# Turning x by DMA transposes, and the heads bank by bank, in a one-core token-attention-expert layer

## The chip, the cores and the metric

The kernel runs on one core of a Trainium2 chip. The metric is the device time of one launch, in microseconds; lower is better. A time is the median of three runs, and the trace is one further execution taken by the hardware profiler. TensorE (PE) does matmuls and transposes into PSUM, VectorE (DVE) and ScalarE (ACT) copy PSUM out and do the elementwise work, GpSimd (POOL) does elementwise work on SBUF, and SyncE (SP) issues DMAs.

## The reference

Eight sequences of 256 tokens, 192 channels. A first layer (tok) embeds the tokens, adds positions, runs one attention and a small MLP with a norm over the whole sequence. A second adds a causal attention of 12 heads of 16 channels on row-normed x, a third an expert layer with a non-causal attention on row-normed x:

```python
h = _L0_tok_ref(x, L0_tok_emb, ...)
h = h + _L0_attn_ref(_layernorm(h, axis=-1), W_qkv, W_proj)
h = h + _L0_ffn_ref(_layernorm(h, axis=-1), w_router, gamma1, ...)
# both attentions, per head:
qkv = x @ W_qkv.T                       # causal; the expert layer has w1 in its place
att = einsum('bhqd,bhkd->bhqk', q, k) * HEAD_DIM ** -0.5
out = einsum('bhqk,bhkd->bhqd', softmax(att), v)
# the expert layer: 4 experts, each takes its 128 best tokens by router score
gate, idx = top_k(swapaxes(probs, 1, 2), cap)
```

## The kernel before, in words

Three phases follow each other, each a software pipeline over the eight sequences written out by hand: `pipeline` calls a step with the sequences that stand in its stages (`soon`, `new`, `mid`, `back`, `last`), four steps written out ahead, a loop of two steps per turn, and a tail. Each engine has its own program for a step, in a fixed order, and waits on semaphores counted per sequence. The phases are called here the tok phase, the causal phase and the expert phase.

Both attentions work in float16 halves: a value is a high half plus a low half. For a sequence, x of 256 tokens lies in `XS[s]` as two token tiles of 128 rows and 512 columns (high and low halves side by side), staged by `stage_halves` on POOL (in the causal phase) or by `stage_masked` (in the expert phase; DVE does it for sequence 0, POOL for the rest). The signal `xc` says that it is complete. The products need it with channels on the partitions, `xT[s]`. So `x_transposes` on PE (line 1233) turns it by eight transposes into PSUM bank 0, once the maxima of the sequence before are done with that bank, and `soon_x` on ACT (line 578, tile `xT`) copies the 1024 columns to SBUF. `front_product` then makes the queries, keys and values (m = 0, 1, 2); for m = 0 it waits for that copy.

Queries and keys are split into `QS[s]` (lines 923, 914 on DVE, 644 on ACT) and turned by `front_T` on PE (line 1271, 24 transposes): six blocks of queries and then six of keys, over banks 0 to 2. One signal, `qkT`, follows the last. DVE copies banks 0 and 1 to `QT[s]` in one instruction (`queries`, line 939, 2048 columns), ACT copies bank 2 (`front_keys`, line 656). The first scores, `front_s1`, wait for both; DVE takes their maxima (line 948) chunk by chunk. With the maxima in place PE turns the queries once more (`front_rT`, line 1271 with 12 transposes), DVE copies them (`requeries`, line 952), and the next step computes the second scores (`mid_s2`), exponentials on ACT (line 665) and, in the causal phase, the cut of the mask on POOL (line 495). PE ends a step with the transposes of the raw heads (`mid_tokens`, line 1342), DVE normalises them (lines 959, 962), PE turns them once more (line 1143).

In the causal phase DVE computes row statistics (line 846 is the last instruction of a set) ahead of `queries`. Line 319 is the last staging instruction of `XS`.

Of the kernel before, what the change touches and what calls it, by code (L numbers as in the profile page):

```python
# [76 lines left out]
def build(nc, d):  # L77
    with ExitStack() as ctx:
# [177 lines left out]
        def head_signals(loop, chunks1, chunks2, own):  # L256
            names = {
                "bn": 1, "ag": 1, "ve": 1, "rs": 3, "x": 1, "xh": 1, "xc": 1, "xT": 1, "xTs": 1,
                "qq": 1, "hq": 1, "qk": 1, "v": 1, "hi": 1, "lo": 1, "vs": 1,
                "qkT": 1, "qTs": 1, "kTs": 1, "s1": chunks1, "max": chunks1,  # L260
# [15 lines left out]
        stored = [sig(f"stored{s}", 8) for s in range(2)]  # L276
        carriers = sem("carriers")
# [50 lines left out]
        def stage_masked(eng, on, n, s):  # L328
# [5 lines left out]
            eng.wait_ge(S["xT"].sem, S["xT"].freed(n))  # L334
# [44 lines left out]
        def _(sp):  # L379
# [19 lines left out]

            sp.wait_ge(B_["o"].sem, B_["o"].done(SEQS - 2))  # L400
# [16 lines left out]
        def _(pool):  # L417
# [24 lines left out]
            def stage(n, s):  # L442
                S = B_
                settle(pool)
                pool.wait_ge(S["x"].sem, S["x"].done(n))
                pool.wait_ge(S["xT"].sem, S["xT"].freed(n))
                stage_halves(pool, nc.gpsimd, S, n, s, tiles(X, n))
# [94 lines left out]
            pool.wait_ge(t_sig, routed)  # L542
            pool.wait_ge(C_["xc"].sem, C_["xc"].done(0))
# [30 lines left out]
        def _(act):  # L574
# [58 lines left out]
            tok_end = pipeline(act, tok_step, 5, late={2: high_halves, 3: lambda: folded(2, W12, 7, DIM),  # L633
                                                       SEQS + 2: lambda: soon_x(B_, 0, 0, B_["v"])})
# [18 lines left out]
            def front_keys(S, n, s):  # L653
# [22 lines left out]
            def causal_step(soon, new, mid, back, last):  # L676
# [13 lines left out]
                if new:  # L690
                    front_keys(S, *new)
# [14 lines left out]
                if soon and not first(soon):  # L706
                    soon_x(S, *soon, S["v"])
# [32 lines left out]
            def ffn_step(soon, new, mid):  # L740
# [11 lines left out]
                if new:  # L752
                    front_keys(S, *new)
# [17 lines left out]
                if soon:  # L771
                    soon_x(S, *soon, S["hm"])
# [7 lines left out]
        def _(dve):  # L780
# [845 lines left out]
```

## Time and profile before

| | |
|---|---|
| median of 3 runs | 546.52 us (545.37 to 547.12) |
| the profiled execution | 544.36 us |
| its span, first to last instruction | 542.5 us |
| PE busy | 436.6 us (80%) |
| DVE busy | 332.6 us (61%) |
| ACT busy | 282.3 us (52%) |
| POOL busy | 223.8 us (41%) |

The tok phase ends near 139 us, the causal phase runs from there to about 322, the expert phase to the end. In the steady part a causal step takes 17.3 us (its first product starts at 243.72 and again at 261.05) and an expert step 22.4 us. A busy share is an average over all of these; what a change is worth is read in the stage where it acts: which wait ends last there. The profiled execution is about 2.2 us below the median of the timed runs, so differences are worked out on the trace and then added to the median.

### The profile page before, as it was taken

The numbers are of one execution on the slowest core, as the hardware profiler recorded it, in microseconds if no ns is written. First come the engines' busy times: TensorE is split into PE (matmuls) and PEld (weight loads), VectorE is DVE, ScalarE is ACT, GpSimd is POOL, SyncE is SP. The second block draws the span as 40 slices with busy tenths as digits, with TensorE's granted clock in tenths as the row PEclk, the third lists the DMA queues.
The fourth block names the chain that finished last, engine by engine and source line by source line (L and its number), as shares of the span: only waits on it lengthen the run. The fifth ranks groups of instructions, "written<-read, shape, count | busy, mean of one in ns | idle before, by whom it ended". The sixth has DMA issues, their size and how long they took to land.

```text
span 542.5 us, 11447 instructions
## 1 busy us (share of the span) xinstructions
PE 436.6 (80%) x4248; PEld 325.4 (60%) x4248; DVE 332.6 (61%) x727; ACT 282.3 (52%) x420; POOL 223.8 (41%) x345
## 2 busy tenths in 40 slices
PE   0889888876548799999998822688999999999895
PEld 0767777765435457766675512464586775867654
DVE  4004588686355677888887665869866564664601
ACT  0022355452226367557664642166957759577580
POOL 3711155365442553466544563304235153421323
PEclk9999899795575999999999655779999999999989
DMA  4903000000000000000004000000000000000000
GB/s 166 355 24 117 2 0 2 0 0 0 1 0 2 1 2 1 2 2 0 0 0 155 1 1 1 0 1 1 2 1 17 16 2 15 15 0 16 1 16 31
DMA packets 6174, 13.14 MB, mean 24 GB/s; under 512 B 915, under 2 KB 5109, under 8 KB 5493
## 3 DMA queue, kind: packets, MB, share of 16 engines
q1 hardware_dynamic: 5364, 11.02, 5.9%
q0 software_dynamic: 768, 1.57, 0.9%
q8 instruction: 26, 0.43, 0.3%
q14 instruction: 16, 0.12, 0.1%
HBM read 11.02 MB, written 1.57 MB: 23 GB/s over the span
## 4 chain that ended last, share of the span: by engine, by line
PE 58%; DVE 14%; ACT 9%; issue 9%; POOL 7%; DMA 1%; POOLq 0%; DVEq 0%; ACTq 0%
PE PS L1110 45%; PE PS L1271 6%; ACT PT L665 4%; PE PS L1143 3%; DVE QS L948 3%; POOL X L421 2%; PE PS L1342 2%; DVE QT L939 1%; PE PS L1233 1%; POOL PT L495 1%; ACT QS L644 1%; DMA X<-in_emb,idx 1%; DVE QS L914 1%; DVE bs L813 1%; POOL rstd L429 1%
## 5 line engine op out<-in xcount | busy, mean ns | idle before, releaser
L948 DVE TENSOR_REDUCE QS<-PS 128x4 f16<-128x1024 f32 (+2 forms) x88 | 100.1, 1178 | 37.0 <-PE PS L1110 35.9
L665 ACT ACTIVATE PT<-PS 128x1024 f32<-128x1024 f32 (+1 forms) x88 | 84.3, 994 | 23.8 <-PE PS L1110 23.7
L1110 PE MATMUL PS<-QT 64*128 64x256 f16 (+1 forms) x768 | 64.4, 268 | 14.6 <-ACT PT L665 6.5
L568 POOL TENSOR_TENSOR fold<-H,fold 128x512 f16<-128x512 f32 x24 | 27.2, 1162 | 88.6 <-ACT H L767 88.6
L1110 PEld LDWEIGHTS PS<-QT 64*128 64x128 f16 x768 | 24.9, 95 | 52.1 <-issue 23.2
L1110 PE MATMUL PS<-PT,VA 128*32 128x256 f32 (+1 forms) x768 | 50.6, 372 | 3.5 <-POOL PT L495 3.3
L1271 PE MATMUL PS<-ident,QS 128*128 128x128 f16 x576 | 40.1, 228 | 9.6 <-DVE QS L914 8.1
L429 POOL TENSOR_TENSOR rstd<-rv,half_neg 128x2 f32<-128x2 f32 x24 | 16.9, 703 | 72.3 <-DVE rv L846 71.7
L1271 PEld LDWEIGHTS PS<-ident,QS 128*128 128x128 f16 x576 | 35.6, 102 | 13.4 <-ACT QS L644 8.7
L578 ACT COPY xT<-PS 128x1024 f16<-128x1024 f16 x16 | 16.1, 1009 | 44.0 <-PE PS L1233 44.0
L495 POOL TENSOR_SCALAR_AFFINE_SELECT PT<-PT 128x1536 f32<-128x1536 f32 x16 | 24.9, 1553 | 28.7 <-ACT PT L665 28.2
L578 ACT COPY PT<-PS 97x512 f32<-97x512 f32 x24 | 14.1, 586 | 42.8 <-PE PS L1143 33.2
L1110 PEld LDWEIGHTS PS<-PT,VA 128*32 128x32 f32 x768 | 19.9, 112 | 22.3 <-issue 12.0
L1110 PE MATMUL PS<-xT,w 128*128 128x256 f16 (+1 forms) x240 | 30.2, 279 | 2.0 <-ACT PT L665 2.0
L1110 PE MATMUL PS<-PT 128*128 128x192 f32 (+2 forms) x128 | 28.5, 368 | 2.5 <-DVE PT L871 2.3
L1110 PE MATMUL PS<-wqkv,xT 128*128 128x192 f16 x240 | 26.2, 269 | 3.1 <-ACT xT L578 3.1
L939 DVE COPY QT<-PS 128x2048 f16<-128x2048 f16 x16 | 19.5, 1220 | 14.7 <-PE PS L1271 13.4
L1110 PEld LDWEIGHTS PS<-xT,w 128*128 128x128 f16 (+1 forms) x240 | 22.5, 99 | 9.3 <-ACT PT L665 4.0
L1110 PE MATMUL PS<-w,xT 128*128 128x192 f16 (+1 forms) x240 | 26.5, 272 | 1.6 <-DVE QT L952 1.6
L1110 PE MATMUL PS<-fold 128*97 128x192 f32 (+1 forms) x72 | 15.5, 376 | 15.0 <-DMA fold<-in_fold_l 13.2
L1110 PEld LDWEIGHTS PS<-wqkv,xT 128*128 128x128 f16 x240 | 22.0, 107 | 6.9 <-issue 6.5
L1110 PEld LDWEIGHTS PS<-PT 128*128 128x128 f32 (+2 forms) x128 | 23.2, 198 | 4.7 <-DVE PT L871 3.4
(169 smaller groups left out, 946.1 us busy)
## 6 DMA issues: line engine op xcount, KB each, us to landing
fold<-in_fold_l SPq DMA_DIRECT2D x2, 1158.0 KB, 6.6
PT<-in_w SPq DMA_DIRECT2D x1, 2016.0 KB, 7.9
fold<-in_w SPq DMA_DIRECT2D x1, 1536.0 KB, 6.2
out<-h SPq DMA_DIRECT2D x8, 192.0 KB, 2.0
fold<-in_fold_r SPq DMA_DIRECT2D x1, 1152.0 KB
PT<-in_wqkv SPq DMA_DIRECT2D x1, 576.0 KB, 15.7
X<-in_emb,idx POOLq DMA_INDIRECT x16, 6.6
pos<-in_pos SPq DMA_DIRECT2D x1, 192.0 KB, 6.9
```

What stands on the lines that cost most here:

```text
L421: pool.indirect_dma_start(X[:, t, :], None, d["emb"], bass.IndirectOffsetOnAxis(ap=idx[:, t:t + 1], axis=0)).then_inc(rows_first if t < 2 ...
L429: nc.gpsimd.tensor_tensor(out, var, half_neg[:, 0:var.shape[1]], ALU.pow).then_inc(sig_out.sem, 1)
L495: nc.gpsimd.affine_select(out=v, in_=v, compare_op=ALU.is_ge, fill=zero, base=0, pattern=[[0, HEADS], [1, P]], channel_multiplier=-1).then ...
L568: nc.gpsimd.tensor_tensor(hidl[s][:, ks], hidf[:, ks], hidh[s][:, ks], ALU.subtract).then_inc(S["hl"].sem, 1)
L578: nc.scalar.copy(dst, src).then_inc(made.sem, 1)
L665: nc.scalar.activation(dst, pair_view(6 - 2 * (k % 2), nh // 2, w), ACT.Exp, scale=SCALE).then_inc(S["exp"].sem, 1)
L939: nc.vector.tensor_copy(QT[s][:, 0:8, :].rearrange("p a b -> p (a b)"), bank(0, 2).bitcast(F16)).then_inc(S["qTs"].sem, 1)
L948: nc.vector.tensor_reduce(dst, pair_view(2 * (k % 2), nh // 2, w), AX.X, ALU.max, negate=True).then_inc(S["max"].sem, 1)
L1110: return nc.tensor.matmul(out, l, r, start=start, stop=stop, skip_group_check=free)
L1143: i = nc.tensor.transpose(dst[0:width, c * TOKENS + h * P:c * TOKENS + (h + 1) * P], src[:, h, c * CH:c * CH + width], ident[:])
L1271: i = nc.tensor.transpose(dst[:, j * TOKENS + h * P:j * TOKENS + (h + 1) * P], QS[s][:, h, 2 * b:2 * b + 2, :].rearrange("p a b -> p (a b) ...
L1342: i = nc.tensor.transpose(bank(4 + h)[:, g * P:(g + 1) * P], OR[s][:, g, h * P:(h + 1) * P], ident[:])
```

## The change

Four things, in the same places of both attention phases.

1. `x_transposes` and `soon_x` are gone. SP issues two DMA transposes per sequence, one for each token tile, from `XS[s]` to `xT[s]`: 128 rows of 512 float16 become 128 partitions of 4 blocks of 128. SP waits for `xc` of that sequence and for the last reader of `xT[s]` (in the causal phase the values product of the sequence two before; in the expert phase its hidden products, `hm`). `front_product` waits until both have landed, and what waited for `xT` or `xTs` to reuse `XS` waits for the landing as well.
2. The order of `front_T` is turned round: bank g now holds the queries and keys of heads 4g to 4g+3, and each of the three banks has a signal of its own.
3. DVE copies banks 0 and 1 by two instructions of 1024 columns, each waiting for its own bank; ACT still copies bank 2 (the function has a new name), and waits for all three. The first scores wait for the two DVE copies; the second chunk waits for ACT's. `requeries` writes the same 1536 columns as three pieces.
4. The output stores leave their loop on SP and stand behind the transposes of the sequence four later; the load of `w1` stands behind all transposes of the causal phase.

On PE, a steady causal step around the end of the first scores (OR: raw heads, XS: x in halves, QS: queries and keys, ON: normalised heads); before:

```order
L1110 MATMUL PS<-QT 128x128 x4
L1143 MATMUL PS<-ident,x 96x128 x4
L1342 MATMUL PS<-ident,OR 128x128 x6
L1229 REGISTER_ALU
L1230 REGISTER_ALU
L1233 MATMUL PS<-ident,XS 128x128 x8
L1271 MATMUL PS<-ident,QS 128x128 x12
L1143 MATMUL PS<-ident,ON 96x128 x4
```

and after:

```order
L1122 MATMUL PS<-QT 128x128 x4
L1155 MATMUL PS<-ident,x 96x128 x4
L1349 MATMUL PS<-ident,OR 128x128 x6
L1316 REGISTER_ALU
L1274 MATMUL PS<-ident,QS 128x128 x12
L1155 MATMUL PS<-ident,ON 96x128 x4
```

The eight transposes of x between the raw heads and the second turn of the queries are gone; nothing else moved.

On PE, a steady expert step around its end (w2h, w2l, w2o: halves of the second layer's weights); before:

```order
L1342 MATMUL PS<-ident,OR 128x128 x6
L1110 MATMUL PS<-w2h,fold 128x192 x12
L1229 REGISTER_ALU
L1230 REGISTER_ALU
L1233 MATMUL PS<-ident,XS 128x128 x8
L1308 REGISTER_ALU
L1271 MATMUL PS<-ident,QS 128x128 x12
L1110 MATMUL PS<-w2l,fold 128x192 x6
L1110 MATMUL PS<-w2o,OT 128x192 x2
L1143 MATMUL PS<-ident,ON 96x128 x4
L1110 MATMUL PS<-w,xT 128x192 x10
```

and after:

```order
L1349 MATMUL PS<-ident,OR 128x128 x6
L1122 MATMUL PS<-w2h,fold 128x192 x12
L1316 REGISTER_ALU
L1274 MATMUL PS<-ident,QS 128x128 x12
L1122 MATMUL PS<-w2l,fold 128x192 x6
L1122 MATMUL PS<-w2o,OT 128x192 x2
L1155 MATMUL PS<-ident,ON 96x128 x4
L1243 ISA
L1122 MATMUL PS<-w,xT 128x192 x10
```

Here too only the transposes of x are gone; the next sequence's first product (`w,xT`), which waits for the landing, stands directly behind.

On SP, the queue from the last causal transposes into the expert phase, after the change, with what each row waits for (b: causal, c: expert; za: the output of a sequence is complete):

```order
L407 DMA_TRANSPOSE xT1<-XS1 128x4x128 [waits b_v,b_xc]
L407 DMA_TRANSPOSE xT1<-XS1 128x4x128
L413 DMA PT0<-in_w1 128x4032 [waits b_o]
L407 DMA_TRANSPOSE xT0<-XS0 128x4x128 [waits b_v,c_xc]
L407 DMA_TRANSPOSE xT0<-XS0 128x4x128
```

Before, SP's queue held only the loads ahead, the load of `w1` and the stores; two transposes now stand in it for each sequence.

The diff, cut to its core (the new row helpers of `front_s1` and `mid_s2` only follow the new order in `QT`):

```diff
+        b_x_landed = [sig(f"b_x_landed{s}", 16) for s in range(2)]
+        c_x_landed = [sig(f"c_x_landed{s}", 16) for s in range(2)]
...
+            def transpose_x(S, landed, n, s, used, count=None):
+                sp.wait_ge(S["xc"].sem, S["xc"].done(n))
+                sp.wait_ge(used.sem, count)
+                for h in range(HALVES):
+                    sp.dma_start_transpose(xT[s][:, :, h * P:(h + 1) * P], XS[s][:, h, :]).then_inc(landed[s].sem, 16)
+
+            for n in range(SEQS):
+                transpose_x(B_, b_x_landed, n, n % 2, B_["v"], B_["v"].freed(n))
...
-            with sp.Fori(0, SEQS // 2) as pair:
-                store(2 * pair, 0)
-                store(2 * pair + 1, 1)
+            for n in range(2):
+                transpose_x(C_, c_x_landed, n, n, B_["v"], B_["v"].done(SEQS - 2 + n))
+            for n in range(2, 4):
+                transpose_x(C_, c_x_landed, n, n % 2, C_["hm"], C_["hm"].freed(n))
+            for n in range(4, SEQS):
+                transpose_x(C_, c_x_landed, n, n % 2, C_["hm"], C_["hm"].freed(n))
+                store(n - 4, n % 2)
+            for n in range(SEQS - 4, SEQS):
+                store(n, n % 2)
...
-            def soon_x(S, n, s, used):
-                evac(xT[s][:].rearrange("p a b -> p (a b)"), bank(0).bitcast(F16), S["xT"], used, S["xTs"], n)
...
-                if soon and not first(soon):
-                    soon_x(S, *soon, S["v"])
...
-            def queries(S, n, s):
-                dve.wait_ge(S["qkT"].sem, S["qkT"].done(n))
+            def first_heads(S, n, s):
                 dve.wait_ge(S["s2"].sem, S["s2"].freed(n))
-                nc.vector.tensor_copy(QT[s][:, 0:8, :].rearrange("p a b -> p (a b)"),
-                                      bank(0, 2).bitcast(F16)).then_inc(S["qTs"].sem, 1)
+                for g in range(2):
+                    dve.wait_ge(S["qkT"].sem, S["qkT"].done(n, g + 1))
+                    nc.vector.tensor_copy(QT[s][:, 4 * g:4 * g + 4, :].rearrange("p a b -> p (a b)"),
+                                          bank(g).bitcast(F16)).then_inc(S["qTs"].sem, 1)
...
-                    pe.wait_ge(S["xTs"].sem, S["xTs"].done(n))
+                    landed = b_x_landed if S is B_ else c_x_landed
+                    pe.wait_ge(landed[s].sem, landed[s].done(n - s, 32))
...
-                slots_T(bank(0, 3).bitcast(F16), s, range(HEADS)).then_inc(S["qkT"].sem, 1)
+                for g in range(GROUPS):
+                    slots_T(bank(g).bitcast(F16), s, [2 * g, 2 * g + 1, HEADS // 2 + 2 * g, HEADS // 2 + 2 * g + 1]).then_inc(S["qkT"].sem, 1)
...
                     if k == 0:
                         pe.wait_ge(S["qTs"].sem, S["qTs"].done(n))
+                    if k == 1:
                         pe.wait_ge(S["kTs"].sem, S["kTs"].done(n))
...
-                if soon:
-                    x_transposes(S, *soon, 4)
```

## Rows read from the trace of the kernel before

**Rows 1.** Page: span; chain by engine; copies of xT (count, busy, mean ns, idle)

```profile
span 542.5 us, 11447 instructions
...
PE 58%; DVE 14%; ACT 9%; issue 9%; POOL 7%; DMA 1%; POOLq 0%; DVEq 0%; ACTq 0%
...
L578 ACT COPY xT<-PS 128x1024 f16<-128x1024 f16 x16 | 16.1, 1009 | 44.0 <-PE PS L1233 44.0
```

**Rows 2.** Timeline (start, length in us, engine, line, [idle, releaser]), tok to causal

```profile
120.15 0.44 POOL L319 TENSOR_TENSOR XS<-X,XS 128x128 f16<-128x128 f32 x1
...
138.83 0.42 PE L1110 MATMUL PS<-mv,mean_of 128*128 128x2 f32 x2
...
142.34 3.36 PE L1110 MATMUL PS<-wqkv,xT 128*128 128x192 f16 x20 [3.08 <-ACT xT L578]
...
155.56 2.72 PE L1271 MATMUL PS<-ident,QS 128*128 128x128 f16 x24 [3.71 <-DVE QS L914]
...
159.60 0.39 PE L1110 MATMUL PS<-maskb,identb 128*128 128x256 bf16 x2 [1.32 <-DVE QT L939]
```

**Rows 3.** Timeline, end of the first causal sequence

```profile
166.29 1.03 PE L1233 MATMUL PS<-ident,XS 128*128 128x128 f16 x8 [1.06 <-DVE QS L948]
...
167.11 1.49 PE L1271 MATMUL PS<-ident,QS 128*128 128x128 f16 x12
```

**Rows 4.** Timeline, causal to expert phase

```profile
330.48 0.28 DVE L319 TENSOR_TENSOR XS<-x,XS 128x128 f16<-128x128 f32 x1
...
331.82 0.18 DVE L984 TENSOR_TENSOR PR<-lexp,lsum 128x16 f32<-128x16 f32 x1
...
336.67 0.59 PE L1359 MATMUL PS<-ident,PR 128*8 128x128 f32 x2 [4.75 <-ACT xT L578]
...
337.06 5.01 PE L1110 MATMUL PS<-w,xT 128*128 128x192 f16 x30
...
342.17 1.81 PE L1271 MATMUL PS<-ident,QS 128*128 128x128 f16 x24
...
345.35 0.61 PE L1110 MATMUL PS<-QT 64*128 64x256 f16 x8 [1.37 <-DVE QT L939]
```

**Rows 5.** Timeline, one steady causal step

```profile
270.92 0.43 POOL L319 TENSOR_TENSOR XS<-X,XS 128x128 f16<-128x128 f16 x1
...
274.35 0.56 DVE L962 TENSOR_TENSOR ON<-PS,rsum 128x384 f32<-128x384 f32 x1
...
278.38 1.82 PE L1110 MATMUL PS<-wqkv,xT 128*128 128x192 f16 x20
...
282.68 1.09 DVE L846 TENSOR_SCALAR rv<-rv 128x2 f32<-128x2 f32 x1
...
283.68 1.21 DVE L939 COPY QT<-PS 128x2048 f16<-128x2048 f16 x1
...
284.95 0.11 PEld L1110 LDWEIGHTS PS<-maskb,identb 128*128 128x128 bf16 x2 [0.47 <-DVE QT L939]
```

**Rows 6.** Timeline, one steady expert step

```profile
432.44 2.37 PE L1110 MATMUL PS<-xT,w 128*128 128x256 f16 x20 [0.31 <-ACT PT L665]
...
443.42 0.61 PE L1233 MATMUL PS<-ident,XS 128*128 128x128 f16 x8
...
443.87 0.83 PE L1271 MATMUL PS<-ident,QS 128*128 128x128 f16 x12
...
446.15 0.99 PE L1110 MATMUL PS<-w,xT 128*128 128x192 f16 x10
```

**Rows 7.** Lines 939, 952: count, ns min/median/max, first and last start, shapes

```profile
L939 DVE COPY QT<-PS x16: 1211/1224/1226, 158.3 to 496.8; 128x2048 f16<-128x2048 f16 x16
...
L952 DVE COPY QT<-PS x16: 948/958/959, 168.6 to 511.5; 128x1536 f16<-128x1536 f16 x16
```

**Rows 8.** Page, DMA issues: transfer, queue, count, KB each, us to landing

```profile
out<-h SPq DMA_DIRECT2D x8, 192.0 KB, 2.0
...
X<-in_emb,idx POOLq DMA_INDIRECT x16, 6.6
```

More of the change, by code:

```diff
@@ L542, in _ @@
             pool.wait_ge(t_sig, routed)
+            pool.wait_ge(b_x_landed[1].sem, b_x_landed[1].done(SEQS - 2, 32))
             pool.wait_ge(C_["xc"].sem, C_["xc"].done(0))
@@ L951, in requeries @@
                 dve.wait_ge(S["rT"].sem, S["rT"].done(n))
[L952 to L953 removed]
+                nc.vector.tensor_copy(QT[s][:].rearrange("p (g a) b -> p g (a b)", g=GROUPS)[:, :, 0:2 * TOKENS],
+                                      bank(1, 2).bitcast(F16)[:, 0:HEADS // 2 * TOKENS].rearrange("p (g c) -> p g c", g=GROUPS)).then_inc(S["rTs"].sem, 1)
             def normalise(S, n, s):
@@ L1064, in _ @@
             dve.wait_ge(C_["bt"].sem, C_["bt"].done(0))
-            dve.wait_ge(B_["xT"].sem, B_["xT"].done(SEQS - 1))
+            dve.wait_ge(b_x_landed[0].sem, b_x_landed[0].done(SEQS - 2, 32))
             stage_masked(dve, nc.vector, 0, 0)
@@ L1224, in tok_step @@
                     mm(bank(4 * s + 2)[:, 0:2], mean_of[:], mv[s][:]).then_inc(a_st.sem, 1)
-            def x_transposes(S, n, s, last_even):
-                pe.wait_ge(S["max"].sem, S["max"].done(n - 1, last_even + 1))
-                pe.wait_ge(S["xc"].sem, S["xc"].done(n))
-                for k in range(4):
-                    for h in range(HALVES):
-                        i = nc.tensor.transpose(bank(0).bitcast(F16)[:, k * TOKENS + h * P:k * TOKENS + (h + 1) * P],
-                                                XS[s][:, h, k * P:(k + 1) * P], ident16[:])
-                i.then_inc(S["xT"].sem, 1)
             def front_product(S, n, s, W, col, passes, m):
                 if m == 0:
-                    pe.wait_ge(S["xTs"].sem, S["xTs"].done(n))
+                    landed = b_x_landed if S is B_ else c_x_landed
+                    pe.wait_ge(landed[s].sem, landed[s].done(n - s, 32))
                     pe.wait_ge(S["rTs"].sem, S["rTs"].done(n - 1))
@@ L1301, in front_s1 @@
                         h = h0 + j
-                        i = mm(bank(pair + j % 2)[:, j // 2 * w:(j // 2 + 1) * w], head_rows(QT[s], h)[:, h // 2, half * P:(half + 1) * P],
-                               head_rows(QT[s], h)[:, HEADS // 2 + h // 2, 0:w], start=(not causal and j < 2), stop=(j >= nh - 2), free=True)
+                        i = mm(bank(pair + j % 2)[:, j // 2 * w:(j // 2 + 1) * w], query_rows(s, h)[:, half * P:(half + 1) * P], key_rows(s, h)[:, 0:w], start=(not causal and j < 2), stop=(j >= nh - 2), free=True)
                     i.then_inc(S["s1"].sem, 1)
@@ L1321, in mid_s2 @@
                         h = h0 + j
-                        i = mm(bank(pair + j % 2)[:, j // 2 * w:(j // 2 + 1) * w], head_rows(QT[s], h)[:, HEADS // 2 + h // 2, kt * P:(kt + 1) * P],
-                               head_rows(QT[s], h)[:, h // 2, TOKENS - w:TOKENS], start=(j < 2), stop=(j >= nh - 2), free=True)
+                        i = mm(bank(pair + j % 2)[:, j // 2 * w:(j // 2 + 1) * w], key_rows(s, h)[:, kt * P:(kt + 1) * P], query_rows(s, h)[:, TOKENS - w:TOKENS], start=(j < 2), stop=(j >= nh - 2), free=True)
                     i.then_inc(S["s2"].sem, 1)
@@ L1431, in causal_step @@
                     mid_tokens(S, *mid)
-                if soon and not first(soon):
-                    x_transposes(S, *soon, 4)
                 if new:
@@ L1544, in second_choice_rows @@
             def second_choice_rows():
-                pe.wait_ge(C_["xTs"].sem, C_["xTs"].done(0))
+                pe.wait_ge(B_["max"].sem, B_["max"].done(SEQS - 1))
                 choice_rows(1)
```

35 lines of the change are left out of this document (15 added, 20 removed).

## The prediction

> **What bounds the kernel now.** I read the page first, then the chain of waits, then the timeline at five places where the change acts. The page says that no engine is full over the 542.5 us span and that the chain that ended last runs 58% on PE, 14% on DVE and only 9% on ACT [rows 1]. So work taken from ACT is worth little by itself: the sixteen copies of xT cost ACT 16.1 us, and 44.0 us of ACT's idle time stand in front of them [rows 1]. What counts is whether a removed instruction stood in a place where PE, or what PE waits for, was the last to arrive. The reader is to see three kinds of place. At the starts of the two attention phases PE stands idle until ACT's copy of xT is done: 3.08 us ahead of the first causal product and 4.75 us ahead of the expert phase's router rows, behind which the first expert product is queued [rows 2, 4]. In a steady causal step a chain through DVE decides: normalise, the copy of the turned heads (line 939), maxima [rows 5]. At the end of a steady expert step PE works without a gap, one instruction behind the other [rows 6].
>
> **The change part by part.** All differences are worked out on the profiled execution (544.36 us, 1.9 us around its span), which is 2.2 us below the median of 546.52; I add them to the median.
>
> *The unknown: how late a pair of DMA transposes lands.* Nothing in the trace shows one. Call T the time from the end of staging (or from the freeing of xT) to the landing of both. Nearest by source and queue is the output store, 192 KB out of SBUF through SP's queue, 2.0 us; each transpose moves 128 KB [rows 8]. Side by side T would be 2.0. One behind the other it would be 4.0, which I take, because the second stands behind the first in the same queue. The other end is the gather with its small rows, 6.6 us for one, 13.2 for two in a row [rows 8]. What T may be without harm: in a steady causal step staging ends at 270.92 + 0.43 = 271.35 and the product of that sequence starts at 278.38, so 7.0 us [rows 5]. In the expert phase POOL stages a step ahead, and SP waits instead for the last hidden product of the sequence two before, at 432.44 + 2.37 = 434.81; the product stands at 446.15, so 11.3 us, 10.9 once PE comes earlier [rows 6]. With T = 4.0 both are covered by PE's own work in between.
>
> *Start of the causal phase.* XS of sequence 0 is staged by 120.15 + 0.44 = 120.59, so with any T in my bounds xT is there by 134 [rows 2]. PE is free at 138.83 + 0.42 = 139.25 and waits until 142.34 for ACT, whose program put the copy behind other work. Late next is PE itself: 3.1 us earlier. The MLP product of the last tok sequence and the statistics behind it follow in PE's order and move with it.
>
> *Heads by bank, first sequence of each phase.* The 24 transposes of the first causal sequence run from 155.56 to 158.28, and the first scores start at 159.60 after DVE's copy [rows 2]. Sixteen are done at 155.56 + 16/24 of 2.72 = 157.37. A copy of 1024 columns is not in the trace; from 1.22 us for 2048 and 0.96 for 1536 a line gives 0.70 us [rows 7]. The second copy can end at 158.07, when PE still turns the third bank; so the scores start at 158.3, 1.3 us earlier. In the expert phase the 24 run 342.17 to 343.98 and the scores start at 345.35 [rows 4]; two copies behind the first bank and DVE's routing rounds in between put the second copy's end near 344.3: 1.0 us earlier.
>
> *Transposes of x between the first maxima and the second turn.* For sequence 1 they sit on the chain: the second turn starts 167.11 instead of 166.29, so 0.8 us go [rows 3]. In the steady causal steps they do not count: behind them PE waits for DVE's normalise (274.35 + 0.56) whatever it did before [rows 5]. In the expert steps they do: 443.42 to 443.87, 0.45 us with PE busy on both sides [rows 6]. Five steps have this shape (sequences 3 to 7): 2.25 us. In the first ones PE waits there for DVE's maxima, and I count nothing.
>
> *Two copies instead of one in the steady causal steps.* Here the bank-wise signal brings nothing. DVE is held in line 846, 1.09 us from 282.68, and starts the copy at 283.68, when all 24 transposes are done; PE's masked first scores then wait for the copy [rows 5]. Two copies of 0.70 are 1.40 against 1.22: +0.18 us, in six steps (sequences 2 to 7) +1.1. Bounds: nothing, if the second starts while the first drains, and +0.25 a step at most, where the wait between them shows. In the expert steps the first scores stand behind other PE work, and the longer copy is covered by it.
>
> *Start of the expert phase.* Staging of sequence 0 ends at 330.76, the router rows could be turned from 332.0 (end of line 984), and the product, 0.4 us behind them, starts at 337.06, because both wait for ACT's copy [rows 4]. After the change the product waits for the landing: 330.76 + 4.0 = 334.8, so 2.3 us earlier. With T = 2.0 it is 4.3, with T = 7.0 it is 0.7 later than now.
>
> *Queue order.* The w1 load moves behind the causal transposes and each store behind the transposes of the sequence four later. Both waited for events that come after those transposes are issued, or have a whole step of slack before their buffer is used again; I count nothing.
>
> Sum: -3.1 - 1.3 - 0.8 + 1.1 - 2.3 - 1.0 - 2.25 = -9.65 us. The profiled execution would be 534.7 and the median 536.9.
>
> **Rivals.**
>
> *The transposes land late (slower).* If T exceeds 7.0, PE waits for it ahead of the first product of each of six causal sequences, and again at the start of the expert phase: about 7 us for each us of T. At T = 7.0 the sum is -9.65 + 3.0 = -6.65, so it turns at T = 8.0. In the middle between that and 13.2, at 10.6, it is 6 x 3.6 + 4.3 - 2.25 - 5.1 (the terms that do not depend on T) = +18.5: 565. At 13.2 the expert steps wait as well, by 434.81 + 13.2 - 446.15 = 1.9 each, and it is 595. For it speaks that the staged halves are read in short runs like the gather's; against it that the store, from SBUF and in SP's queue too, is three times as fast [rows 8].
>
> The Trainium skill speaks for this rival: in "VectorE: DVE Perf Modes", section "The three transpose paths", it gives 1309 ns for one 128x128 block on the DMA path against 390 ns on TensorE, and in its section "Rules for kernel authors" it advises TensorE where the result may lie in PSUM. Eight blocks one after another would be an estimate of T = 10.5 and 564 us. Two overlapping transfers of four blocks each would by the same figure be about 5.2, and the forecast would hold. No row here shows a DMA transpose, so the trace does not decide.
>
> *The earlier starts are taken back.* Behind each start stand chains over POOL, ACT and DVE that I followed only by their order. If another of them ends as late as now, the terms of the two starts and of the first sequences (3.1, 1.3, 0.8, 2.3, 1.0) go, and +1.1 - 2.25 = -1.15 remain: 545.4, no change. Against it: the waits ahead of these places name ACT's copy and DVE's copy, both of which go or come earlier [rows 2, 4].
>
> *The transposes run side by side (T = 2.0).* Then the expert phase starts 2.0 us earlier still: 534.9.
>
> **How the numbers follow.** A difference below 0.3% (1.6 us) counts as none, about what a measurement of this kernel can tell. Forecast, T up to 7 with the starts earlier, 0.67 (its own range is 534.5 to 540, from T = 2.0 and T = 7.0), of which side by side is 0.15; starts taken back 0.10; late landing 0.19; T between 7 and 8, still faster, 0.04. Faster: 0.67 + 0.04 = 0.71; no change 0.10; slower 0.19. The range for 8 in 10 takes in part of the late landing: from 533, a little below T = 2.0 with the smaller copy cost, to 558, which is T near 9.6.
>
> **What would show it.** The landing of the DMA transposes after their issue is the first row to read. Right: no PE idle time named after xT in the causal steps, the first causal product near 139.3, the first expert product about 2 us sooner after its staging than now, expert steps 0.45 us shorter, causal steps 0.1 to 0.2 longer with two copies of about 0.70 between line 846 and the masked scores. Wrong: causal steps longer by a us or more with PE waiting for xT (T over 7), or expert steps of the same length as now, which would say that something else than PE closes them.

## The result, and the profile after

The kernel after takes 532.57 us (median of 4 executions, 531.13 to 533.28), the kernel before beside it 545.94 us: a ratio of 0.976, interval 0.973 to 0.980. Run again beside the last experiments it took 534.17 against 546.29, the same ratio (0.972 to 0.979). The profiled execution took 532.78 us, 531.0 of it the span: 11.5 us less than before. The medians lie 13.4 apart, because the profiled execution of before was 1.6 us under the median it has here, and that of after was at its own. The working is judged on the 11.5.

The page of after, span and chain by engine [rows 1]:

```profile
span 531.0 us, 11193 instructions
...
PE 57%; DVE 16%; issue 9%; ACT 9%; POOL 5%; DMA 2%; POOLq 0%; ACTq 0%; DVEq 0%; SPq 0%
...
xT<-XS SPq DMA_TRANSPOSE x32, 2.5
```

The chain looks much as before; the sixteen copies of xT are gone, and the new row is the 32 DMA transposes, landing 2.5 us after issue in the median. The reader sees little here; the places tell more. Timeline from the tok phase to the first causal scores (start, length, engine, line; idle and releaser in brackets), the same places as [rows 2] and, last, [rows 3]:

```profile
139.07 0.42 PE L1122 MATMUL PS<-mv,mean_of 128*128 128x2 f32 x2
139.35 2.92 PE L1122 MATMUL PS<-wqkv,xT 128*128 128x192 f16 x20
142.10 1.50 PE L1122 MATMUL PS<-W,PT 96*128 96x192 f32 x8
...
150.91 2.72 PE L1274 MATMUL PS<-ident,QS 128*128 128x128 f16 x24 [3.71 <-DVE QS L925]
153.56 0.61 PE L1122 MATMUL PS<-maskb,identb 128*128 128x256 bf16 x2
...
160.03 0.84 PE L1274 MATMUL PS<-ident,QS 128*128 128x128 f16 x12 [1.12 <-DVE QS L960]
```

The product starts with no idle behind the statistics, and the scores (153.56) follow the turned heads at once; no gap waits for xT or for DVE's copy any more. What the forecast did not have is in the lengths: the second product here, W on PT, takes 1.50 us. Before it took

```profile
145.49 2.82 PE L1110 MATMUL PS<-W,PT 96*128 96x192 f32 x8
```

and the granted clock of these stretches says why (stretch; its length; PE busy, PEld busy, DVE, ACT, POOL; then the granted clock, DMA share, GB/s). Before:

```profile
142.00:145.00 3.00, 2.67 (x17) 2.49 (x18) 0.48 (x1) 0.08 (x1) 2.33 (x4) 0.50 0.00 0
145.00:148.00 3.00, 3.00 (x13) 2.76 (x10) 0.00 (x0) 0.00 (x0) 0.22 (x1) 0.50 0.02 5
```

and after:

```profile
139.00:142.00 3.00, 3.00 (x23) 2.87 (x22) 0.60 (x4) 1.57 (x3) 2.55 (x7) 0.56 0.00 0
142.00:145.00 3.00, 1.60 (x12) 1.30 (x9) 1.29 (x3) 0.49 (x1) 2.33 (x4) 1.00 0.27 55
```

Before, PE came to the product out of 3.08 us of idle time and worked through it at the lower of its two levels (0.50 is 1.2 GHz); after, it came out of work, and the clock rose to 1.00 (2.4 GHz) within the product.

The start of the expert phase, as [rows 4]:

```profile
323.90 0.28 DVE L321 TENSOR_TENSOR XS<-x,XS 128x128 f16<-128x128 f32 x1
324.21 2.50 SPq L407 DMA_TRANSPOSE xT<-XS  x2
...
328.04 4.94 PE L1122 MATMUL PS<-w,xT 128*128 128x192 f16 x30 [1.90 <-DMA xT<-XS]
333.13 1.50 PE L1274 MATMUL PS<-ident,QS 128*128 128x128 f16 x24 [0.15 <-DVE QS L925]
335.22 0.91 PE L1122 MATMUL PS<-QT 64*128 64x256 f16 x8 [0.59 <-DVE QT L951]
```

Staging ends at 324.18 and the product starts at 328.04: T is 3.9 us (4.0 forecast). A steady causal step, as [rows 5], and the copies, as [rows 7] (count; ns min/median/max; first and last start; shapes):

```profile
263.93 0.43 POOL L321 TENSOR_TENSOR XS<-X,XS 128x128 f16<-128x128 f16 x1
...
271.47 1.82 PE L1122 MATMUL PS<-wqkv,xT 128*128 128x192 f16 x20
...
276.77 1.28 DVE L951 COPY QT<-PS 128x1024 f16<-128x1024 f16 x2
```

```profile
L951 DVE COPY QT<-PS x32: 672/680/692, 152.0 to 485.5; 128x1024 f16<-128x1024 f16 x32
```

From 264.36 to 271.47 there are 7.1 us for a landing of 3.8, and nothing waits for xT. Two copies of 0.68 us take 1.28 together; the second starts 0.60 us behind the first. (The pair lands 3.7 to 5.2 us after its first issue over the sixteen sequences; all of these are covered but that of the expert start.)

The account on the traces. The marks are the statistics' matmul ahead of the first product, the first turn of the heads, DVE's copy of the turned queries (line 952, after: 964) of the first and last causal and of the first and last expert sequence, and the end. Before they stand at 138.83, 155.56, 168.64, 292.16, 354.23, 511.48 and 542.5, after at 139.07, 150.91, 160.91, 285.31, 344.10, 500.58 and 531.0.

| stretch | before | after | difference | forecast |
|---|---|---|---|---|
| up to the statistics | 138.83 | 139.07 | +0.24 | 0 |
| A: to the first turn | 16.73 | 11.84 | -4.89 | -3.1 |
| B: to the first causal copy of turned queries | 13.08 | 10.00 | -3.08 | -1.3 - 0.8 |
| C: the seven others of the causal phase | 123.52 | 124.40 | +0.88 | +1.1 |
| D: to the first expert copy | 62.07 | 58.79 | -3.28 | -2.3 - 1.0 |
| E: the seven others of the expert phase | 157.25 | 156.48 | -0.77 | -2.25 |
| F: to the end | 31.02 | 30.42 | -0.60 | 0 |
| sum | 542.5 | 531.0 | -11.50 | -9.65 |

C and D came as worked out. A and B brought 2.8 us more than forecast, and E 1.5 less. The experiments ask why; their stretches A to F are read with the same marks.

One execution is not the kernel, though. Up to the first turn, eleven profiled kernels below and here have the same causal start by DMA: seven have 11.84 to 11.87 us in A, four 12.91 to 12.93. The kernel after itself, run once more, is one of the four: A 12.92, B 10.01, C 124.39, D 58.79, E 156.48, a span of 532.4, which is 10.1 under before and not 11.5. Of before there is one trace. The part up to the statistics, in which no edit but the last one's fillers gives PE other work, took from 135.0 to 140.7 us.

### The profile page after: what moved, and what is told of

The parts are those of the page before. It is cut to its first block, busy times and chain, and to the rows that moved or that the text cites. A ratio compares the mean times of both kernels' runs of the same rounds, so it can differ in the third digit from the quotient of the medians.

```text
span 531.0 us, 11193 instructions
## 1 busy us (share of the span) xinstructions
PE 423.6 (80%) x4112; PEld 315.1 (59%) x4120; DVE 332.9 (63%) x743; ACT 266.4 (50%) x404; POOL 223.8 (42%) x345
## 3 DMA queue, kind: packets, MB, share of 16 engines
q1 hardware_dynamic: 22772, 15.22, 10.5%
## 4 chain that ended last, share of the span: by engine, by line
PE 57%; DVE 16%; issue 9%; ACT 9%; POOL 5%; DMA 2%; POOLq 0%; ACTq 0%; DVEq 0%; SPq 0%
PE PS L1122 45%; PE PS L1274 6%; ACT PT L680 4%; DVE QS L960 4%; PE PS L1155 4%; POOL X L439 2%; PE PS L1349 2%; DVE QT L951 2%; DVE QS L925 1%; ACT QS L659 1%; DMA X<-in_emb,idx 1%; DVE ON L974 1%; DVE bs L824 1%; DVE top L1007 1%; POOL PT L490 1%
## 5 line engine op out<-in xcount | busy, mean ns | idle before, releaser
L597 ACT COPY OT<-PS 96x512 f32<-96x512 f32 x16 | 9.3, 581 | 60.6 <-PE PS L1155 60.6
L1122 PEld LDWEIGHTS PS<-w,xT 128*128 128x128 f16 (+1 forms) x240 | 23.4, 110 | 6.7 <-issue 3.7
L1122 PE MATMUL PS<-fold 128*97 128x192 f32 (+1 forms) x72 | 14.4, 357 | 15.0 <-DMA fold<-in_fold_l 12.2
L925 DVE SCALAR_TENSOR_TENSOR QS<-PS,QS 128x192 f16<-128x192 f32 x64 | 19.8, 352 | 9.9 <-ACT QS L659 8.7
L686 ACT COPY OR<-PS 128x768 f32<-128x768 f32 x16 | 12.6, 790 | 25.7 <-PE PS L1122 25.7
```

Of the source, the lines that this page charges most:

```text
L597: nc.scalar.copy(dst, src).then_inc(made.sem, 1)
L686: nc.scalar.copy(OR[s][:].rearrange("p a b -> p (a b)"), bank(4, 2)[:, 0:GROUPS * TOKENS]).then_inc(S["or"].sem, 1)
L925: return nc.vector.scalar_tensor_tensor(q[:, :, slot * HD:(slot + 1) * HD], v, 1 / WS, q[:, :, 0:HD], ALU.mult, ALU.subtract)
L1122: return nc.tensor.matmul(out, l, r, start=start, stop=stop, skip_group_check=free)
```

## The experiments

### The start of the causal phase: wait or clock

Two kernels start from the kernel before. In one only the first causal sequence is turned by DMA:

```diff
+            sp.wait_ge(B_["xc"].sem, B_["xc"].done(0))
+            for h in range(HALVES):
+                sp.dma_start_transpose(xT[0][:, :, h * P:(h + 1) * P], XS[0][:, h, :]).then_inc(x0_landed, 16)
...
```

> The kernel before, with x of the first causal sequence alone turned by the two DMA transposes; everything else is as before. Theory A (the wait and TensorE's clock together): the first product starts at 139.3 instead of 142.3, the granted clock between 139 and 145 is well above the 0.50 of before, the 20 matmuls take about 2.9 us instead of 3.36 and the MLP product 1.5 instead of 2.8, so the first turn of the heads starts near 151 (155.56 before: -4.6); span near 537.9, time about 4.6 us under the kernel before, near 541.3. Theory B (the wait alone): the product is 3.1 us earlier and as long as before, the first turn starts near 152.5, time about 3.1 us under the kernel before, near 542.8. Theory C (another chain closes the start): the product is earlier, but the turn starts at 155.6 as before, no change.

In the other the wait stays, and PE fills it with work that nobody uses:

```diff
+                for _ in range(24):
+                    nc.tensor.transpose(bank(1).bitcast(F16)[:, 0:P], ident16[:], ident16[:])
                 for m in range(2):
                     front_product(B_, 0, 0, *W_B, m)
```

> The kernel before, with 24 transposes of a constant matrix (their result is overwritten) on TensorE in the gap of 3.08 us ahead of the first causal product; the product still waits for ScalarE's copy. Theory A (clock): the product starts at 142.3 as before, but behind a busy TensorE, at a granted clock above 0.50; the 20 matmuls and the MLP product take 1 to 2 us less together, the first turn of the heads starts 1 to 2 us earlier than 155.56; time 1 to 2.5 us under the kernel before (about 544). Theory B (the wait alone): durations and all later starts as before, time 545.9, or a little over it if the 24 end after the copy.

Measured: 539.78 us with the DMA (ratio to before 0.990, 0.987 to 0.993), 542.42 with the filler (0.996, 0.993 to 0.999); before was 545.36. The first kernel's timeline, then the second's:

```profile
140.35 0.42 PE L1117 MATMUL PS<-mv,mean_of 128*128 128x2 f32 x2
140.64 2.84 PE L1117 MATMUL PS<-wqkv,xT 128*128 128x192 f16 x20
143.31 1.50 PE L1117 MATMUL PS<-W,PT 96*128 96x192 f32 x8
...
152.21 2.72 PE L1278 MATMUL PS<-ident,QS 128*128 128x128 f16 x24 [3.72 <-DVE QS L921]
```

```profile
140.34 0.42 PE L1110 MATMUL PS<-mv,mean_of 128*128 128x2 f32 x2
140.63 2.72 PE L1259 MATMUL PS<-ident 128*128 128x128 f16 x24
143.65 2.40 PE L1110 MATMUL PS<-wqkv,xT 128*128 128x192 f16 x20 [0.30 <-ACT xT L578]
145.88 1.50 PE L1110 MATMUL PS<-W,PT 96*128 96x192 f32 x8
...
154.63 2.72 PE L1273 MATMUL PS<-ident,QS 128*128 128x128 f16 x24 [3.71 <-DVE QS L914]
```

Stretch A is 11.86 us with the DMA alone, as in the full change (11.84), and 14.29 with the filler, 2.44 under the 16.73 of before, although the product still waits for ACT and starts 3.31 us behind the statistics' matmul (before 3.51). Its 20 matmuls take 2.40 instead of 3.36, and W on PT 1.50 instead of 2.82. So theory A holds in these traces: of the 4.9 us some 3.1 are the wait, and most of the rest is the clock that the wait had kept low. The two executions with a wait were not alike ahead of it (the W product of the sequence before took 1.52 us with the filler, 2.87 in before), so the 2.4 us could in part be the execution. The medians, over 12 and 20 runs, say the same as the traces: a wait that stays and is filled makes the kernel 2.9 us faster, closed it makes it 5.6 faster.

### The heads: one copy or two, and the gap in front of the scores

The kernel after with one copy that waits for all 24 transposes:

```diff
-                for g in range(2):
-                    dve.wait_ge(S["qkT"].sem, S["qkT"].done(n, g + 1))
-                    nc.vector.tensor_copy(QT[s][:, 4 * g:4 * g + 4, :]...
+                dve.wait_ge(S["qkT"].sem, S["qkT"].done(n))
+                nc.vector.tensor_copy(QT[s][:, 0:8, :]...
...
                         pe.wait_ge(S["qTs"].sem, S["qTs"].done(n))
+                        pe.wait_ge(S["kTs"].sem, S["kTs"].done(n))
                     if k == 1:
-                        pe.wait_ge(S["kTs"].sem, S["kTs"].done(n))
```

> The kernel after, with the heads' part undone in effect: VectorE copies the two banks in one instruction of 2048 columns that waits for all 24 transposes, and the first scores wait for ScalarE's copy as well, as before. By the terms of the forecast: first causal sequence +1.3, first expert sequence +1.0, six steady causal steps 0.14 shorter each by the trace of after (-0.8): +1.5 us, 534.1. If the bank-wise signals bring nothing and only the second copy costs: -0.8, 531.8.

The same with one copy behind the second bank (`S["qkT"].done(n, 2)`):

> The kernel after with one copy of 2048 columns that waits for the second bank's signal (16 of 24 transposes), in place of two copies of 1024. First sequences: the copy ends 157.37 - 155.56 + 1.22 = 3.0 us behind the turn's start instead of 2.7, +0.3 each; six steady causal steps -0.07 to -0.14 each, -0.4 to -0.8. Sum -0.2 to +0.2: 532.4 to 532.8, the same. Rival: the steps are not set by the copies (their extra 0.14 comes from something else, as the DMA traffic), and the time is 533.2.

And the first of the two with ten unused transposes ahead of the first scores:

```diff
                     if k == 0:
+                        if causal and is_(n, 0):
+                            fill(4, 10)
                         pe.wait_ge(S["qTs"].sem, S["qTs"].done(n))
```

> The kernel with the heads copied whole (one copy behind all 24 transposes), and ten transposes of a constant matrix (result unused) on TensorE in the 1.4 us between the turned heads and the first scores of the first causal sequence. In the copied-whole kernel that sequence ran at a granted clock of 0.50 from 148 to 169, and from the copy of the turned keys to the copy of the turned queries it took 8.95 us, against 6.24 in the kernel after. Theory A (a large part of what the bank-wise copies bring is TensorE's clock): with the gap filled the clock rises in the scores as in the kernel after, and the same stretch takes about 7.5 us, though the scores start no earlier; time 1 to 1.5 us under the copied-whole kernel (about 537). Theory B (only the wait counts): 8.95 us and 538.1 as without the filler.

Measured: 538.09 us copied whole (530.91 to 539.52 over its executions; ratio 0.983, 0.977 to 0.989), 534.32 with one copy behind the second bank (0.981, 0.977 to 0.985), 536.76 with the filler (0.980, 0.976 to 0.985). The intervals overlap, so only the stretches can tell the three apart. B is 12.72 copied whole, 10.56 with one copy behind the second bank, 10.00 in after. So one copied-whole execution is 2.7 us behind the bank-wise one there, where the forecast had 1.3. Timeline, copied whole, and then with the filler:

```profile
157.68 0.61 PE L1121 MATMUL PS<-maskb,identb 128*128 128x256 bf16 x2 [1.39 <-DVE QT L950]
...
164.79 1.46 PE L1273 MATMUL PS<-ident,QS 128*128 128x128 f16 x12 [1.06 <-DVE QS L959]
```

```profile
152.34 2.72 PE L1280 MATMUL PS<-ident,QS 128*128 128x128 f16 x24 [3.72 <-DVE QS L925]
...
156.45 0.45 PE L1121 MATMUL PS<-maskb,identb 128*128 128x256 bf16 x2 [0.32 <-DVE QT L950]
...
162.54 0.84 PE L1280 MATMUL PS<-ident,QS 128*128 128x128 f16 x12 [1.12 <-DVE QS L959]
```

and the granted clock with the filler:

```profile
157.00:160.00 3.00, 1.90 (x18) 0.57 (x14) 2.74 (x3) 2.95 (x4) 0.00 (x0) 1.00 0.00 0
```

In both the scores start 4.11 us behind the turn (copied whole it starts at 153.57). With the filler the twelve transposes of the second turn take 0.84 instead of 1.46, the clock is 1.00 from 157 (copied whole it stood at 0.50 from 148 to 169), B is 11.08 instead of 12.72, and the stretch of the expectation 7.31 instead of 8.95. So 1.6 of the 2.7 us are the clock, by these two executions. They differ ahead of the filler too (A 12.91 copied whole, 11.87 with it), and the step behind gives 1.07 of the 1.6 back (20.65 us for 19.58), so the pair doesn't show how much the filler itself is worth.

Four executions show the sizes without it, three of them at the lower level over all of B. The granted clock over B with the heads and the transposes of x as before (the kernel of `x0_landed`), copied whole, bank by bank (the kernel with one filled expert step below, whose causal phase is that of after) and in after:

```profile
152.00:166.00 14.00, 10.45 (x77) 6.07 (x78) 7.00 (x8) 2.58 (x3) 2.12 (x3) 0.50 0.00 1
153.00:166.00 13.00, 9.35 (x69) 5.21 (x70) 7.07 (x8) 5.39 (x6) 2.47 (x3) 0.50 0.00 1
148.00:160.00 12.00, 10.00 (x70) 5.21 (x70) 7.40 (x10) 5.39 (x6) 2.47 (x3) 0.50 0.00 1
151.00:161.00 10.00, 7.53 (x69) 4.34 (x69) 6.70 (x8) 5.24 (x5) 1.81 (x3) 0.78 0.01 2
```

Their B is 13.50, 12.72, 11.31 and 10.00 us. At 0.50 throughout, the transposes of x are worth 0.78 us (forecast 0.8) and the bank-wise signals 1.41 (forecast 1.3); the other 1.31 of after is the clock, which in that execution rose in the scores. With the filler the clock is as high as in after (0.79 over B), and the bank-wise signals are worth 1.08.

Against the expectations, copied whole came out 4 us slower than expected (538.09 for 534.1). With one copy behind the second bank the time is as expected that of after (534.32, and 534.17 for after run again on the same chip), and with the filler it is near theory A (536.76). C of the two one-copy kernels without filler is 123.86 and 123.87: the second copy costs 0.5 us in the seven steps of C, 0.15 in the first and 0.06 or 0.07 in each of the others, not 0.18. At the first expert sequence copying whole puts the scores 2.9 us behind the turn for 2.09, but D grows by only 0.21, because the staging there comes 0.57 us sooner behind the last causal copy.

### The expert steps: work put back in the place of the transposes

Eight unused transposes where those of x stood, in five steps, then in the one step ahead of them alone:

```diff
+                if soon and not (isinstance(soon[0], int) and soon[0] < 3):
+                    pe.wait_ge(S["max"].sem, S["max"].done(new[0], 5))
+                    fill(0, 8)
                 if new:
                     front_rT(S, *new)
...
```

> The kernel after, with eight transposes of a constant matrix (result unused) on TensorE where the eight transposes of x stood in the expert steps, in the five steps that stage sequences 3 to 7. If TensorE closes these steps, as the forecast has it, each is 0.37 to 0.45 us longer again: +1.9 to +2.25, 534.5 to 534.8, with a period of 22.4 us. If something else closes them, the period stays at 22.05 and the time at 532.6.

> The kernel after, with eight transposes of a constant matrix (result unused) in the one expert step that stages sequence 2, in which TensorE now waits 1.06 us for VectorE's maxima and the product behind it takes 1.75 us at a granted clock of 0.61 (before: 0.99 at 1.00). Theory clock: with the filler the granted clock from 365 to 371 stays at 1.00, the product takes 0.99 again, the turn of the next heads starts about 0.9 us earlier: 531.7. Rival (the slow product comes from something else, as the DMA transposes beside it): the product takes 1.75 us still, and the time is 532.6 or 0.1 above.

Measured: 536.54 us and 532.24 us (ratios 0.984, 0.979 to 0.988, and 0.976, 0.971 to 0.981). With the five, E is 158.84, 2.36 over after, a period of 22.50 for 22.05: PE closes these steps, as forecast. With the one, E is 155.61, 0.87 under after. The same product before the change, then the step in after, its granted clock, and the step with the filler:

```profile
378.51 0.99 PE L1110 MATMUL PS<-w,xT 128*128 128x192 f16 x10 [0.48 <-DVE QT L952]
```

```profile
366.48 1.07 PE L1274 MATMUL PS<-ident,QS 128*128 128x128 f16 x12 [1.06 <-DVE QS L960]
...
368.68 1.75 PE L1122 MATMUL PS<-w,xT 128*128 128x192 f16 x10 [0.26 <-DVE QT L964]
```

```profile
368.00:371.00 3.00, 2.74 (x21) 1.71 (x20) 1.80 (x5) 0.78 (x2) 0.00 (x0) 0.61 0.02 5
```

```profile
364.32 0.62 PE L1485 MATMUL PS<-ident 128*128 128x128 f16 x8
365.45 0.84 PE L1274 MATMUL PS<-ident,QS 128*128 128x128 f16 x12 [0.51 <-DVE QS L960]
...
367.44 0.99 PE L1122 MATMUL PS<-w,xT 128*128 128x192 f16 x10 [0.48 <-DVE QT L964]
```

In after PE idles where the transposes of x stood, the granted clock falls to 0.61 in the mean of the stretch, and the product takes 1.75 us; with unused work in the gap it takes 0.99, as it did before the change. That doesn't show that the filler did it. Nine of the profiled executions have the bare gap of 1.06 us there: in four the product takes 1.34 to 1.76 us, in the five others 0.99, with no filler in that place, and E is 154.5 to 155.6 too. The five executions with work there (the three with the transposes of x, and two with fillers) all have 0.99. So the gap makes the slow product possible at most, it doesn't make it certain; which executions it hits is open, and the medians of 532.24 and 532.57 don't tell the two kernels apart.

### How late a landing may be

Four DMA transposes of half the size for each sequence, and four more ahead of the two (there SP also waits for the landing of the sequence before):

```diff
                 for h in range(HALVES):
-                    sp.dma_start_transpose(xT[s][:, :, h * P:(h + 1) * P], XS[s][:, h, :])
+                    for k in (0, 2):
+                        sp.dma_start_transpose(xT[s][:, k:k + 2, h * P:(h + 1) * P], XS[s][:, h, k * P:(k + 2) * P])
```

```diff
+                for e in range(4):
+                    sp.dma_start_transpose(junk[:, :, e * P:(e + 1) * P], XS[s][:, e % 2, :])
                 for h in range(HALVES):
                     sp.dma_start_transpose(xT[s][:, :, h * P:(h + 1) * P], XS[s][:, h, :])
```

> The kernel after, with four DMA transposes of 128x256 for a sequence in place of two of 128x512. If each issue costs what it cost (1.25 us whatever its size), the last lands about 3.9 + 2.5 = 6.4 us after staging: covered in the causal steps (7.1 us), +2.5 us at the start of the expert phase, 535.1. If the cost goes by the blocks, landing stays at 3.9 us, 532.6.

> The kernel after, with four more DMA transposes into an unused tile ahead of the two of each sequence. At 1.25 us each in the same queue the two land 3.9 + 5.0 = 8.9 us after staging. Theory (a landing is free up to about 7.1 us in a causal step, and then costs its excess in each of six steps, and all of it at the start of the expert phase): 6 x 1.8 + 5.0 = +15.8, 548.4, slower than the kernel before; TensorE waits for xT ahead of the first product of the causal steps. Rival (the queue runs them beside each other, landing under 7 us): +2 to +3, 535.

Measured: 537.73 us (ratio 0.985, 0.980 to 0.991) and 554.64 (1.018, 1.012 to 1.023, slower than before). Four halves: issue durations (ns min/median/max), and the expert start, where staging ends at 326.72:

```profile
L408 SPq DMA_TRANSPOSE xT<-XS x64: 1168/1247/2136, 123.1 to 477.4; - x64
```

```profile
332.99 4.98 PE L1123 MATMUL PS<-w,xT 128*128 128x192 f16 x30 [4.31 <-DMA xT<-XS]
```

A transpose of 128x256 holds the queue as long as one of 128x512, so T is 6.3 us; D grows by 2.79 and C (124.41) not at all: in the causal steps 6.3 us are covered, as forecast. With six DMAs in a row D grows by 5.12 (forecast 5.0), but C by 18.56, not by 10.8. Four causal steps of this kernel, one behind the other, with one staging:

```profile
223.60 3.13 PE L1129 MATMUL PS<-wqkv,xT 128*128 128x192 f16 x20 [2.90 <-DMA xT<-XS]
...
234.85 0.43 POOL L322 TENSOR_TENSOR XS<-X,XS 128x128 f16<-128x128 f16 x1
...
244.40 1.82 PE L1129 MATMUL PS<-wqkv,xT 128*128 128x192 f16 x20 [1.94 <-DMA xT<-XS]
...
263.80 3.35 PE L1129 MATMUL PS<-wqkv,xT 128*128 128x192 f16 x20 [1.86 <-DMA xT<-XS]
...
285.99 1.82 PE L1129 MATMUL PS<-wqkv,xT 128*128 128x192 f16 x20 [3.12 <-DMA xT<-XS]
```

PE waits for xT, and T is 244.40 - 235.28 = 9.1. That step took 19.49 us, which is 17.48 plus the 2.0 by which 9.1 exceeds 7.1, so the excess of T is paid as forecast. But T is not the same in all steps: three of the six pairs landed 10.0 to 10.4 us after staging, and PE's six waits add up to 13.9 us for the 10.8 forecast. And behind three of the six waits the product took 3.13 to 3.35 us, behind the others 1.82: 4.2 us more, so in half of the steps the wait is paid a second time in the clock. The length of the wait doesn't say in which (1.86 us before the 3.35, 3.12 before a 1.82). The Trainium skill describes this in "TensorE: Matmul & The Clock Gate", section "HAM oscillation — how this bites in real kernels": a kernel whose matmuls wait for DMAs again and again pays for the waits and then for slower matmuls. The three products of 3.13 to 3.35 us agree, the three of 1.82 don't.

### Filling PE's gaps on purpose

The kernel after once more as a control; unused transposes ahead of the first two expert products; and unused transposes in most gaps of the two first sequences, in the end of the tok phase, in the expert step of sequence 2 and in the last sequence, by lines like these:

```diff
+                if S is B_ and is_(n, 0):
+                    fill(0, 32)
                 pe.wait_ge(S["hi"].sem, S["hi"].done(n))
...
                 if m == 0:
+                    if S is C_ and is_(n, 0):
+                        fill(4, 16)
```

> The kernel after once more, beside the three that follow: about 532.6, and, if the granted clock in the first sequences differs from one execution to the next as the runs so far suggest, a spread of some us between its executions, with the higher mean clock in the shorter ones.

> The kernel after with transposes of a constant matrix (result unused) on TensorE in its idle time ahead of the first expert product (40 ahead of the router rows, 16 ahead of the product) and 8 ahead of the second product. Theory A (clock): the first product's 30 matmuls take about 2.8 us instead of 4.94, and the turn of the heads starts up to 2 us earlier; time 1.5 to 2.5 us under the kernel after (530 to 531). Theory B (VectorE and GpSimd close this start, as the first turn waits 0.15 us for VectorE's split): the product is shorter, but the turn starts at most 0.5 us earlier, 532.3.

> The kernel after with transposes of a constant matrix (results unused) in most of TensorE's gaps at the end of the tok phase, in the first sequence of each attention phase, in the expert step of sequence 2 and in the last sequence. If the granted clock is what makes these places slow, the durations read in the kernel after at 0.50 halve: first causal turn -1.2, products of the first two sequences -1.0 and -1.2, first expert product -2.1, second expert sequence's -1.7 and its turn -0.6, sequence 2's -0.8, last sequence's hidden products -1.3: -9.9, of which some stand beside a wait for VectorE; I expect -4 to -8, 525 to 529. If the fillers only delay what stands behind them, 533 or more.

Measured: 534.17 us the control (531.26 to 534.72), 535.02 with the fill in the expert phase alone (ratio to before 0.979, 0.975 to 0.983), 527.29 with most gaps filled (526.38 to 530.34; 0.966, 0.962 to 0.969). The last beats both kernels: 6.9 us under the control on the same chip, though it issues more work; the mean granted clock of the profiled executions is 0.946 for 0.904. First its rows at the two starts, then the expert start of the kernel with the fill there alone:

```profile
140.28 1.81 PE L1122 MATMUL PS<-wqkv,xT 128*128 128x192 f16 x20
...
152.41 1.50 PE L1289 MATMUL PS<-ident,QS 128*128 128x128 f16 x24 [0.41 <-DVE QS L925]
...
328.44 2.67 PE L1122 MATMUL PS<-w,xT 128*128 128x192 f16 x30 [1.26 <-DMA xT<-XS]
```

```profile
329.93 4.98 PE L1122 MATMUL PS<-w,xT 128*128 128x192 f16 x30 [3.08 <-DMA xT<-XS]
```

Most gaps filled, the first expert product takes 2.67 us instead of 4.94 and the 24 transposes of the first turn 1.50 instead of 2.72. On the spans it is 6.7 us under the control: D 56.52 for 58.79, E 153.54 for 156.47, A and B together 21.26 for 22.93. With the fill in the expert phase alone the expectation of 530 to 531 was missed. There the pair landed 5.9 us after staging (323.99 to 329.93), PE idled 3.08 us behind the fill, and the product took 4.98: D grew by 2.49 us, while E is 2.0 shorter (154.47). Why that one landing was late is open; the median says that this fill alone brought nothing. A product that is faster only at its end doesn't help at this start: copied whole it takes 4.19 us, and the turn still starts 5.07 us behind its start (after: 4.94 and 5.09), because it waits for DVE's split.

## Why the prediction was right or wrong, by its own steps

- **From the profiled execution to the median, +2.2: failed, and the larger part of the miss.** The median came out 4.3 us under the forecast, 532.57 for 536.9; on the traces it was 1.9, 532.78 for 534.7. The forecast carried over the 2.2 us by which one execution of before lay under its median, and the profiled execution of after lay at its own. Executions of before took from 540.78 to 548.91 us, far more than the 0.3% that the forecast allowed for, so that distance was luck of one execution.
- **Start of the causal phase, -3.1: the wait was right, the size wrong.** This is the term that failed in the sum itself: A lost 4.89 us (3.8 in the control). The forecast moved the later instructions with their old durations, and no bound of its range had faster ones. But a wait and the clock behind it are one term: the product W on PT went from 2.82 to 1.50 us, and with the gap filled instead of closed A lost 2.4 us as well. The trace of before held a hint: the same 24 transposes take 2.72 us in [rows 2] and 1.81 in [rows 4].
- **Heads by bank, first causal sequence, -1.3 (with the x transposes, -2.1): right at an equal clock.** There they are worth 1.41 and 0.78. B lost 3.08 because in after the clock rose in the scores; in an execution where it didn't, B is 11.31 for the 10.00 of after.
- **Start of the expert phase, -2.3, and its first heads, -1.0: right.** D lost 3.28. From the end of staging to the product it is 2.44 (6.30 to 3.86), from the turn to the scores 1.09 (3.18 to 2.09), of which 0.3 is the shorter turn (1.81 to 1.50); ahead of the staging 0.25 was lost. Here PE came out of idle time before and after alike, and the 30 matmuls took 5.01 and 4.94 us.
- **Two copies, +1.1: right in sum by luck, not in its parts.** C grew by 0.88, a part of it (0.5) by the copies. With one copy C is 0.34 over before as well (0.07 to 0.09 in each of four steady steps, 0.32 in the last, 0.30 less in the first); where only the first sequence is turned by DMA it is not (123.53). The cause was not settled.
- **Five expert steps, -2.25: right in kind, too large, given back in part.** Four periods are 0.36 us shorter (22.42 to 22.06 in three of them), the last is as long as before; eight transposes put back cost about 0.45 in each of five. Where the 0.09 between the two comes from is open. And the first two steps (copies of sequence 0 to 2) take 45.98 us for 45.28 before, with the slow product of 1.75 us among them, where the forecast counted nothing because PE waits at that place. In the executions of the changed kernels in which that product took 0.99 us the two steps took 45.1 or less.
- **Rival, transposes land late: didn't happen, and its threshold was right.** T is 3.9 at the expert start and at most 5.2 in the causal steps; 6.3 was covered there, 9.1 was paid with 2.0 us a step, and with 9.0 to 10.4 the kernel was slower than before. The Trainium skill gives 1309 ns for one block in "VectorE: DVE Perf Modes", section "The three transpose paths". Eight of them one after another, an estimate of 10.5 us, did not come: eight blocks in two DMAs took 3.9 us, eight in four took 6.3.
- **Rival, starts taken back: didn't happen.** Both starts came earlier by more than their terms.

On the traces the 1.9 us are A and B (2.8) against E (1.5), and F. Executions of one kernel differ in their mean granted clock: of eleven of before, the two with the highest, 0.903, took 543.78 and 544.42 us, and the one with the lowest, 0.886, took 548.91. Stretch F, -0.60, is of that kind: no part of the change touches it, and in these kernels it lies between 29.5 and 31.7.

## What to carry to other kernels

Where a change closes or opens a gap in front of PE, price the gap and then read the granted clock of what stands behind it: matmuls behind a closed gap took as little as half their time here, and behind a gap that was opened the next product was slower in four executions of nine. Compare stretches at an equal granted clock before putting a difference down to an edit, and don't carry the distance of one execution from its median over to another kernel. A DMA transpose was priced here by the DMA and by its place in its queue, at two sizes: so few large ones, issued early enough to have their landing covered.

## What the runs showed of the hardware that I had not expected

- A DMA transpose from SBUF to SBUF held SP's queue for 1.25 us in the median, with 128x512 float16 and with 128x256 alike. In after 21 of 32 landed 2.4 to 2.7 us after their issue, the others up to 4.0 (over all runs up to 5.0).
- PE doing useless transposes in most of its gaps made the kernel 6.9 us (1.3%) faster, with a mean granted clock of 0.946 for 0.904.
- Two copies of 1024 columns out of PSUM took 1.28 us behind one another, one of 2048 took 1.22.
